# Second norm moved into the first stage, with DMA transposes and a DRAM store; two PSUM banks for the probability product

## The chip, the cores and the metric

The kernel runs on 1 core of one Trainium2 chip. The metric is the device time of an execution in microseconds (us). Engines are named as the profile names them: PE is TensorE's matmuls (PEld its weight loads), DVE is VectorE, ACT is ScalarE, POOL is GpSimd, SP is SyncE, whose queue issues the DMAs here.

## What is computed

One decoder block on x of 4 x 1024 x 512 in float32. Cut to its three parts:

```python
x = x + attn(layernorm(x))          # "attn": p = xn @ in_w.T; h, gate = split(p); gate = silu(gate)
                                    #   h = (causal grouped conv, 4 taps, 8 groups)(h) * gate; residual = h
                                    #   m = silu(layernorm(h) @ fc_w.T + fc_b) @ cproj_w + cproj_b
                                    #   return (m + residual) @ out_w.T
x = x + xattn(layernorm(x), ctx, mask)   # 8 heads, 64 keys: softmax(q k) v, then Wo
x = x + ffn(layernorm(x))           # top-1 router over 8 experts with capacity 512, one shared weight We
```

The norms that feed the three parts are called the first, second and third norm here; the change is about the second.

## The kernel before, in words

PE works on fp16 pairs: each fp32 operand is split into a high and a low half, and a product is three matmuls into one PSUM bank (`product3`, L70 to L72). What a product contracts over has to lie on the partitions, so each normalised row block is transposed.

**First stage** (`a_sp`, `a_pe`, `a_act`, `a_dve`, `a_pool`). Eight tiles t of 512 rows. In a tile, the loop over 8 groups g does the input product for h into bank 0 and for the gate into bank 1 (24 matmuls of 512 columns), and behind these the convolution of group g-1 (18 of 256). For each group ACT and DVE take h out of bank 0 as halves of sums (ACT L815, L819, DVE L906, L908, ACT L822, DVE L917, L922), ACT makes the gate (L826). For group g-1 ACT copies the second tap pair (L832), DVE makes hh (L937 to L943), ACT its high half (L837) and square (L840), DVE the low half (L947), POOL the sums hsum and qsum (L1072, L1077). PE's input product of the next group waits until bank 0 is empty (`p_lo_done` of L908, `d_done` of L906). Behind the groups come the two MLP products and the output products; DVE adds them to the residual in `x1_part` (L990), and that is x1, the input of the second norm. SP stores each tile's x1 to `x1_dram` and loads the next rows of x in its place: `xs` has two halves of 4 sub-blocks of 128 rows.

**The first norm** of the next tile is made during the tile: DVE's `ln_stats` in groups 2 to 5 and `ln_var`, POOL's `ln_factors` (L221, L223) after group 7, then ACT's `normalise_x` for the sub-blocks s = 0 to 3 behind the group loop (L191 normalises to `xf`, L194 makes the high half in `xhl`), POOL's `xt_lo_part` (L198, the low half) and SP's `transpose_x` (two DMA transposes a sub-block, L178) into `xT`. `xf` and `xhl` have two buffers each, so s = 2 and 3 wait for the transposes of s = 0 and 1 (`xt_landed`).

**Between the stages** PE builds the attention's weights from the context (`slot` jobs).

**Second stage** (`b_sp`, `b_pe`, `b_act`, `b_dve`, `b_pool`). 32 sub-blocks of 128 rows go through a pipeline, one step each. In step k the sub-block k-2 gets the second norm (`LN2_AT`), k-3 is transposed on PE into bank 0 (`T2_AT`, four fp32 transposes L1221, then `hi_part` on ACT L1303, `lo_part` on DVE L1423), k-4 gets its scores S (12 matmuls) and softmax, k-6 the probability product PV into bank 3 and the third norm, k-7 its transposes (T3), the router product and the expert product WE, k-8 is finished and stored. The first 4 sub-blocks were normalised and transposed at the end of the first stage already. PE's order in a step is: PT (transposes of the probabilities), T2, S, T3, two small counting matmuls, PV, router, WE. The ring `xr` is the same memory as `xs`; SP loads x1 back into it, one sub-block a step. All orders are written out by hand, and each engine runs its own list in order.

Of the kernel before, what the change touches and what calls it, by code (L numbers as in the profile page):

```python
# [13 lines left out]
P = 128  # L14
# [61 lines left out]
def bass_decoder_kernel(  # L76
# [5 lines left out]
    x1_dram = nc.dram_tensor("x1_scratch", (B * HALVES, P, SUBS, D), F32).ap()  # L82
    out_v = out.rearrange("b (s p) d -> (b s) p d", p=P)

    top = ExitStack()
    with top:
# [58 lines left out]
        xh_done, xl_done, xt_go = sem("xh_done"), sem("xl_done"), sem("xt_go")  # L145
# [16 lines left out]
        out_done, x1_done, x1_stored = sem("out_done"), sem("x1_done"), sem("x1_stored")  # L162

# [7 lines left out]
        def transpose_x(sp, t, s):  # L171

            if s == 0:
                at_least(sp, ipg, GROUPS * t)
            sp.wait_ge(xl_done, SUBS * t + s + 1)
            sp.sem_inc(xt_go, 1)
            for q in range(2):
                sp.dma_start(xT[:, q, :, s * P:(s + 1) * P], xhl[:, s % 2, q, :], transpose=True)\  # L178
                  .then_inc(xt_landed[s % 2], 16)

        def xt_all(eng, t):

            for n in range(2):
                eng.wait_ge(xt_landed[n], XT_PER_TILE * t + XT_PER_TILE)

        def normalise_x(act, t, half, s):
            if s == 0:
                act.wait_ge(nb_done, t + 1)
            at_least(act, xl_done, SUBS * t + s - 1)
            at_least(act, xt_landed[s % 2], XT_PER_TILE * t + 32 * (s // 2))  # L190
            act.activation(xf[:, s % 2, :], xs[:, half, s, :], ACT.Identity, bias=nb[:, s:s + 1],  # L191
                           scale=rs[:, s:s + 1]).then_inc(xn_done, 1)
            act.wait_ge(xn_done, SUBS * t + s + 1)
            act.activation(xhl[:, s % 2, 0, :], xf[:, s % 2, :], ACT.Copy).then_inc(xh_done, 1)  # L194

        def xt_lo_part(pool, t, s):
            pool.wait_ge(xh_done, SUBS * t + s + 1)
# [3 lines left out]
        def ln_stats(dve, t, half, s, b_use):  # L201
            if s == 0:
                dve.wait_ge(x_landed[half], 16 * (b_use + 1))
            dve.bn_stats(bn[:, s, :], xs[:, half, s, :]).then_inc(bn_done, 1)

        def ln_var(dve, t):

            carry(dve, pad_dve[:, :], (bn_done, SUBS * t + SUBS), (xn_done, SUBS * t))
# [3 lines left out]
            dve.wait_ge(mv_done, t + 1)  # L212
# [12 lines left out]
        def residual(pool, t, half):  # L225
            for s in range(SUBS):
                pool.wait_ge(xn_done, SUBS * t + s + 1)
# [93 lines left out]
        def prep_sp(sp):  # L321
# [13 lines left out]
            for s in range(2):  # L335
                transpose_x(sp, 0, s)
# [5 lines left out]
            for s in range(2, SUBS):  # L342
                transpose_x(sp, 0, s)
# [133 lines left out]
        def prep_dve(dve):  # L477
# [10 lines left out]
            dve.memset(ones1[:, :], 1.0).then_inc(p_vec, 1)  # L488
            for s in range(SUBS):
                ln_stats(dve, 0, 0, s, 0)  # L490
# [106 lines left out]
        def a_sp(sp):  # L597
            def tile(b, half, rows):
                t = HALVES * b + half
                for s in range(SUBS):  # L600
                    transpose_x(sp, t + 1, s)

                sp.wait_ge(x1_done, SUBS * t + SUBS)
                sp.dma_start(x1_dram[t], xs[:, half, :, :]).then_inc(x1_stored, 16)
                sp.wait_ge(x1_stored, 16 * t + 16)
                sp.dma_start(xs[:, half, :, :], rows).then_inc(x_landed[half], 16)

            for half in range(HALVES):
                tile(0, half, x_v[1, half])
            with sp.Fori(1, B - 1) as b:  # L610
                for half in range(HALVES):
                    tile(b, half, x_v[b + 1, half])

            tile(B - 1, 0, x1_dram[0])

            kn = "(k p) n -> p k n"
            sp.wait_ge(ipg, TILES * GROUPS)
            sp.dma_start(wq_raw, WqT.rearrange(kn, p=P)).then_inc(landed["wq"], 16)
            sp.dma_start(wo_raw, Wo.rearrange(kn, p=P)).then_inc(landed["wo"], 16)
            for s in range(SUBS):  # L620
                transpose_x(sp, TILES, s)
# [5 lines left out]
            sp.wait_ge(x1_stored, 16 * TILES)  # L627
            sp.dma_start(xs[:, 1, :, :], x1_dram[1]).then_inc(x_landed[1], 16)

        def a_pe(pe):  # L630
            def in_proj(t, g, gate_half):
                o = bank[1 if gate_half else 0]
                if g == 0:
                    at_least(pe, t_done, SUBS * t)
                    if not gate_half:
                        xt_all(pe, t)
# [160 lines left out]
        def a_act(act):  # L797
            def mid_part(t, m):
# [6 lines left out]
                at_least(act, out_done, SUBS * t)  # L805
                act.activation(mT[:, 0, m, :], mm_s[:, m % 2, :], ACT.Copy, scale=MID_SCALE).then_inc(mt_hi, 1)

            def tile(b, half, last=False):
                t = HALVES * b + half
                for g in range(GROUPS + 1):  # L810
# [17 lines left out]
                    if g >= 1:  # L828
# [6 lines left out]
                        if q == 0:  # L835
# [5 lines left out]
                                       scale=1.0 / (P_SCALE * W_SCALE)).then_inc(h_sq, 1)  # L841
                if last:
# [3 lines left out]
                for s in range(SUBS):  # L846
                    normalise_x(act, t + 1, 1 - half, s)
# [5 lines left out]
            for half in range(HALVES):  # L853
                tile(0, half)
# [40 lines left out]
        def a_dve(dve):  # L895
# [97 lines left out]
            def tile(b, half, last=False):  # L993
                t = HALVES * b + half
                for g in range(GROUPS + 1):
# [32 lines left out]
                for s in range(SUBS):  # L1028
                    x1_part(t, half, s)

# [28 lines left out]
        def a_pool(pool):  # L1059
            def tile(b, half, last=False):  # L1060
                t = HALVES * b + half
                for g in range(GROUPS):
                    n = GROUPS * t + g
                    pool.wait_ge(h_done, n + 1)
                    if g == 0:
# [13 lines left out]
                    if g == GROUPS - 1:  # L1079
                        ln_factors(pool, t + 1)  # L1080
# [3 lines left out]
                for s in range(SUBS):  # L1084
                    xt_lo_part(pool, t + 1, s)
                if not last:
                    residual(pool, t + 1, 1 - half)
# [8 lines left out]
            for half in range(HALVES):  # L1096
                tile(0, half)
            with pool.Fori(1, B - 1) as b:
                for half in range(HALVES):
# [21 lines left out]
        bn2, mv2, va2, rs2 = cb_("bn2", [P, 6]), cb_("mv2", [P, 2, 2]), cb_("va2", [P, 2]), cb_("rs2", [P, 2])  # L1121
        bn3, mv3, va3, rs3 = cb_("bn3", [P, 6]), cb_("mv3", [P, 2, 2]), cb_("va3", [P, 2]), cb_("rs3", [P, 2])
        nm2, nb2 = cb_("nm2", [P, 2]), cb_("nb2", [P, 2])
        nm3, nb3 = cb_("nm3", [P, 2]), cb_("nb3", [P, 2])
        xn2, xn3 = cb_("xn2", [P, 2, D]), cb_("xn3", [P, 2, D])
        x2T, x3T = cb_("x2T", [P, 2, 2, KD, P], F16), cb_("x3T", [P, 2, 2, KD, P], F16)
# [10 lines left out]
        T2_B, S_B, PT_B, PV_B, T3_B = bank[0:5]  # L1137
# [9 lines left out]
        bn2_done, mv2_done, va2_done, rs2_done, xn2_done = (sem("bn2_done"), sem("mv2_done"), sem("va2_done"),  # L1147
                                                           sem("rs2_done"), sem("xn2_done"))
        bn3_done, mv3_done, va3_done, rs3_done, xn3_done = (sem("bn3_done"), sem("mv3_done"), sem("va3_done"),
                                                           sem("rs3_done"), sem("xn3_done"))  # L1150
        nm2_done, nb2_done, nm3_done, nb3_done = sem("nm2_done"), sem("nb2_done"), sem("nm3_done"), sem("nb3_done")
        t2_tr, t2_hi, t2_lo = sem("t2_tr"), sem("t2_hi"), sem("t2_lo")
# [16 lines left out]
        LN2_AT, T2_AT, S_AT, PV_AT, WE_AT, Y_AT = 2, 3, 4, 6, 7, 8  # L1169
# [5 lines left out]

        AHEAD = SUBS

        def fresh(j):

            return not isinstance(j, int) or AHEAD <= j < NSUB  # L1180

# [15 lines left out]
        def b_sp(sp):  # L1197
# [3 lines left out]
            sp.dma_start(be_row[:, :], be.partition_broadcast(P)).then_inc(w_landed["be"], 16)  # L1201

            def step(b, k, j):
                y = j(Y_AT)
# [389 lines left out]
```

## Time and profile before

| | us |
|---|---|
| median of 3 runs | 1319.35 (1318.09 to 1319.53) |
| profiled execution | 1320.04 |
| its span, first to last instruction | 1318.2 |
| PE busy | 1279.0 (97%) |
| DVE busy | 810.4 (61%) |
| ACT busy | 571.0 (43%) |
| POOL busy | 519.6 (39%) |

A busy share counts the time in which at least one instruction of the engine is under way. Matmuls overlap in the records, so their pace is the distance of their starts, not their duration. An idle time in brackets on a timeline is the time in which the engine did nothing just before the instruction, and behind it stands what released it.

### The profile page before, as it was taken

Reading aid. Unit: us, or ns where it says so; the run is one execution under the profiler, and the core shown is the slowest. Engines: PE = TensorE matmul, PEld = TensorE weight load, DVE = VectorE, ACT = ScalarE, POOL = GpSimd, SP = SyncE. Lnnn points to the kernel's source line nnn. Section 1 sums busy time; section 2 is a strip of 40 time slices with the busy share of each in tenths; the row PEclk is TensorE's granted clock in tenths of the full one; section 3 lists DMA queues with packets and bytes.
Section 4 is the critical chain, followed back from the end, with each engine's and each line's share of the span. In section 5 each row is a group of like instructions: output and inputs, shape, how many; then the busy total and the mean of one; then the engine's idle time right before and its main releaser. Section 6 shows DMA issues by size and latency. Waiting matters only on the chain. (4 is left out here: it accounts for less than half of the span.)

```text
span 1318.2 us, 20433 instructions
## 1 busy us (share of the span) xinstructions
PE 1279.0 (97%) x7084; PEld 665.0 (50%) x7084; DVE 810.4 (61%) x1980; ACT 571.0 (43%) x1408; POOL 519.6 (39%) x529
## 2 busy tenths in 40 slices
PE   5999999999999999999999999999996999999997
PEld 2455455445545545554554554455453555555553
DVE  5766358427436743733763474285685888888875
ACT  5543234314324422431432343144395666666662
POOL 1324304403421430431243044034205777777764
PEclk9999999999999999999999999999998999999999
DMA  9700110110011011011001101102210111111111
GB/s 329 249 1 1 32 64 1 32 65 1 12 27 58 2 32 66 1 25 68 6 1 32 65 1 32 65 1 78 62 54 9 47 51 59 56 57 57 51 39 41
DMA packets 62742, 63.63 MB, mean 48 GB/s; under 512 B 42544, under 2 KB 43312, under 8 KB 60592
## 3 DMA queue, kind: packets, MB, share of 16 engines
q1 hardware_dynamic: 61776, 62.24, 15.3%
q8 instruction: 58, 0.95, 0.3%
q14 instruction: 44, 0.36, 0.1%
q10 hardware_dynamic: 864, 0.08, 0.0%
HBM read 36.09 MB, written 16.78 MB: 40 GB/s over the span
## 5 line engine op out<-in xcount | busy, mean ns | idle before, releaser
L70 PE MATMUL bank<-xT,in_w 128*128 128x512 f16 x512 | 194.8, 380 | 2.2 <-issue 2.1
L72 PE MATMUL bank<-xT,in_w 128*128 128x512 f16 x512 | 194.7, 380 | 0.0
L71 PE MATMUL bank<-xT,in_w 128*128 128x512 f16 x512 | 194.6, 380 | 0.0
L1072 POOL TENSOR_TENSOR hsum<-hh 128x512 f32<-128x512 f32 x8 | 10.2, 1272 | 316.2 <-DVE hh L943 316.2
L1072 POOL TENSOR_TENSOR hsum<-hsum,hh 128x512 f32<-128x512 f32 x48 | 61.1, 1272 | 175.0 <-DVE hh L943 175.0
L815 ACT ACTIVATE work<-bank 128x512 f16<-128x512 f32 x64 | 37.3, 582 | 170.3 <-PE bank L72 170.3
L837 ACT ACTIVATE hT<-hh 128x512 f16<-128x512 f32 x64 | 40.3, 630 | 140.8 <-DVE hh L943 140.8
L947 DVE SCALAR_TENSOR_TENSOR hT<-hh,hT 128x512 f16<-128x512 f32 x64 | 73.9, 1154 | 44.5 <-ACT hT L837 44.5
L70 PE MATMUL bank<-hT,conv_fc_w 128*128 128x512 f16 x256 | 97.0, 379 | 0.0
L71 PE MATMUL bank<-hT,conv_fc_w 128*128 128x512 f16 x256 | 97.0, 379 | 0.0
L72 PE MATMUL bank<-hT,conv_fc_w 128*128 128x512 f16 x256 | 97.0, 379 | 0.0
L70 PE MATMUL bank<-out_w,hT 128*128 128x512 f16 x256 | 97.0, 379 | 0.0
L71 PE MATMUL bank<-out_w,hT 128*128 128x512 f16 x256 | 97.0, 379 | 0.0
L72 PE MATMUL bank<-out_w,hT 128*128 128x512 f16 x256 | 97.0, 379 | 0.0
L990 DVE SCALAR_TENSOR_TENSOR xs<-bank,xs 128x512 f32<-128x512 f32 x32 | 22.1, 691 | 115.9 <-PE bank L72 115.9
L1322 ACT ACTIVATE ex<-sc,mx 128x64 f32<-128x64 f32 x256 | 85.3, 334 | 11.1 <-DVE mx L1450 10.0
L1077 POOL TENSOR_TENSOR qsum<-qsum,sq 128x512 f32<-128x512 f32 x48 | 82.6, 1720 | 0.0
L191 ACT ACTIVATE xn<-xs,nb,rs 128x512 f32<-128x512 f32 x36 | 29.1, 808 | 122.6 <-DMA xT<-xn 97.5
L72 PEld LDWEIGHTS bank<-xT,in_w 128*128 128x128 f16 x512 | 50.2, 98 | 61.0 <-issue 0.8
L70 PEld LDWEIGHTS bank<-xT,in_w 128*128 128x128 f16 x512 | 50.1, 98 | 58.7 <-issue 3.6
L71 PEld LDWEIGHTS bank<-xT,in_w 128*128 128x128 f16 x512 | 50.2, 98 | 55.5 <-issue 0.8
L70 PE MATMUL bank<-work,conv_fc_w 128*128 128x257 f16 (+1 forms) x256 | 69.7, 272 | 1.5 <-DVE tails L922 1.5
(255 smaller groups left out, 3259.5 us busy)
## 6 DMA issues: line engine op xcount, KB each, us to landing
xs<-in_x_dram SPq DMA_DIRECT2D x8, 1024.0 KB, 5.3
x_scratch<-xs SPq DMA_DIRECT2D x8, 1024.0 KB, 3.9
out_dram<-xs SPq DMA_DIRECT2D x32, 256.0 KB, 2.0
xs<-x_scratch SPq DMA_DIRECT2D x24, 256.0 KB, 3.0
stage<-in_fc_wT_dram SPq DMA_DIRECT2D x2, 1024.0 KB, 9.4
raw<-in_out_wT_dram SPq DMA_DIRECT2D x2, 1024.0 KB, 13.6
raw<-in_cproj_w_dram SPq DMA_DIRECT2D x2, 1024.0 KB, 14.5
stage<-in_in_wT_dram SPq DMA_DIRECT2D x2, 1024.0 KB, 6.9
```

The source lines that it names most:

```text
L70: pe.matmul(out, l_hi, r_hi, start=start and n == 0, stop=False)
L71: pe.matmul(out, l_hi, r_lo, start=False, stop=False)
L72: mm = pe.matmul(out, l_lo, r_hi, start=False, stop=stop and n == last)
L191: act.activation(xf[:, s % 2, :], xs[:, half, s, :], ACT.Identity, bias=nb[:, s:s + 1], scale=rs[:, s:s + 1]).then_inc(xn_done, 1)
L815: act.activation(cv[:, g % 2, 0:2, HALO:HALO + HALF], bank[0][:, :].rearrange("p (i q) -> p q i", q=2), ACT.Copy, scale=P_SCALE / (W_SCALE ...
L837: act.activation(hT[:, 0, q, :], hh[:, q % 2, :], ACT.Copy, scale=H_SCALE / (P_SCALE * W_SCALE)).then_inc(h_hi, 1)
L947: dve.scalar_tensor_tensor(hT[:, 1, g, :], hh[:, g % 2, :], H_SCALE / (P_SCALE * W_SCALE), hT[:, 0, g, :], ALU.mult, ALU.subtract).then_in ...
L990: dve.scalar_tensor_tensor(xs[:, half, s, :], bank[OUT_BANK[s]][:, :], 1.0 / (H_SCALE * W_SCALE), xs[:, half, s, :], ALU.mult, ALU.add).th ...
L1072: pool.tensor_tensor(hsum[:, :], first_h, hh[:, g % 2, :], ALU.add)\
L1077: pool.tensor_tensor(qsum[:, :], first_q, sq[:, g % 2, :], ALU.add)\
L1322: e = act.activation(ex[:, (k - S_AT) % 4, h, :], sc[:, q, h, :], ACT.Exp, scale=-1.0, bias=mx[:, q, h:h + 1], accum_out=su[:, q, h:h + 1])
```

## The change

The second norm moves from the second stage into the first. After `x1_part` of a tile's sub-blocks DVE takes their statistics at once; in the next tile POOL makes the factors, ACT normalises sub-block s in its group loop at g = s, POOL makes the low half of sub-block g-1 at its group g, SP transposes them by DMA into `mT` and stores the tile (1 MB) to a new DRAM tensor `x2t_dram`. The row sets of both norms share one numbering n (2t-1 the first norm's rows of tile t, 2t+2 the second norm's). The next rows of x are loaded only after the fourth normalise, and their statistics move from groups 2 to 5 to groups 5 to 8. The last tile's second norm (`ROWS7`) is made in the second stage's steps 4 to 7. In the second stage SP loads each tile's transposed rows (1 MB) into two buffers in turn; LN2 and T2 are gone, and the bank of T2 becomes the second one of PV.

```diff
         def a_sp(sp):
-            def tile(b, half, rows):
+            def tile(b, half, rows, first=False):
                 t = HALVES * b + half
+                if not first:
+                    sp.wait_ge(x1_done, SUBS * t)
+                    sp.sem_inc(sp_go, 1)
+                    sp.dma_start(x1_dram[t - 1], xs[:, 1 - half, :, :]).then_inc(x1_stored, 16)
+                    for s in range(2):
+                        transpose_x(sp, 2 * t, s, mT)
+                    sp.wait_ge(x1_stored, 16 * t)
+                    sp.sem_inc(sp_go, 1)
+                    sp.wait_ge(xn_done, SUBS * (2 * t) + SUBS)
+                    sp.sem_inc(sp_go, 1)
+                    sp.dma_start(xs[:, 1 - half, :, :], rows).then_inc(x_landed[1 - half], 16)
+                    for s in range(2, SUBS):
+                        transpose_x(sp, 2 * t, s, mT)
+                    xt_all(sp, 2 * t)
+                    sp.sem_inc(sp_go, 1)
+                    sp.dma_start(x2t_dram[t - 1], mT[:, :, :, :]).then_inc(x2t_stored, 16)
+                sp.wait_ge(ipg, GROUPS * t + GROUPS)
+                sp.sem_inc(sp_go, 1)
+
+            def next_rows(t):
                 for s in range(SUBS):
-                    transpose_x(sp, t + 1, s)
-
-                sp.wait_ge(x1_done, SUBS * t + SUBS)
-                sp.dma_start(x1_dram[t], xs[:, half, :, :]).then_inc(x1_stored, 16)
-                sp.wait_ge(x1_stored, 16 * t + 16)
-                sp.dma_start(xs[:, half, :, :], rows).then_inc(x_landed[half], 16)
...
+                    transpose_x(sp, 2 * t + 1, s, xT)
...
         def a_act(act):
...
                         act.activation(sq[:, q % 2, :], hh[:, q % 2, :], ACT.Square,
                                        scale=1.0 / (P_SCALE * W_SCALE)).then_inc(h_sq, 1)
+                    if g < SUBS and not first:
+                        normalise_x(act, 2 * t, 1 - half, g)
...
         def a_dve(dve):
...
-                    if 2 <= g < 2 + SUBS:
-                        ln_stats(dve, t + 1, 1 - half, g - 2, b + half)
-                    if g == 2 + SUBS:
-                        ln_var(dve, t + 1)
                     if g >= 1:
                         h_part(t, g - 1)
                         h_lo_part(t, g - 1)
+                    if g > GROUPS - SUBS and not last:
+                        if g == GROUPS - SUBS + 1:
+                            dve.wait_ge(x_landed[1 - half], 16 * (b + half + 1))
+                        ln_stats(dve, 1 - half, g - GROUPS + SUBS - 1)
+                if not last:
+                    ln_var(dve, 2 * t + 1)
...
                 for s in range(SUBS):
                     x1_part(t, half, s)
+                    dve.wait_ge(x1_done, SUBS * t + s + 1)
+                    ln_stats(dve, half, s)
+                ln_var(dve, rows2_of(t))
...
         def a_pool(pool):
...
+                if not first:
+                    ln_factors(pool, 2 * t)
                 for g in range(GROUPS):
                     n = GROUPS * t + g
                     pool.wait_ge(h_done, n + 1)
+                    if g <= SUBS and g > 0 and not first:
+                        xt_lo_part(pool, 2 * t, g - 1)
...
-        T2_B, S_B, PT_B, PV_B, T3_B = bank[0:5]
+        S_B, PT_B, T3_B = bank[1], bank[2], bank[4]
+        PV_BANK = (bank[3], bank[0])
...
         def b_sp(sp):
...
+            sp.dma_start(x2T[1][:, :, :, :], x2t_dram[1]).then_inc(x2t_landed[1], 16)
+            for q in range(SUBS):
+                transpose_x(sp, ROWS7, q, x2T_last)
+            sp.wait_ge(x1_stored, 16 * TILES)
+            sp.dma_start(xs[:, 1, :, :], x1_dram[1]).then_inc(x_landed[1], 16)
...
         def b_pe(pe):
...
-                if fresh(t):
-                    pe.wait_ge(xn2_done, t - AHEAD + 1)
-                    at_least(pe, t2_lo, t - AHEAD)
-                    transpose4(T2_B, xn2[:, (k - T2_AT) % 2, :], t2_tr)
...
-                    at_least(pe, x2_done, p)
-                    product3(pe, PV_B[:, :], pairs(prT[:, (k - PV_AT) % 2], batch_of(vw_w, pb_), PAIRS))\
+                    at_least(pe, x2_done, p - 1)
+                    product3(pe, PV_BANK[(k - PV_AT) % 2][:, :], pairs(prT[:, (k - PV_AT) % 2], batch_of(vw_w, pb_), PAIRS))\
...
         def b_act(act):
...
+                if real(s) and s < SUBS:
+                    normalise_x(act, ROWS7, 1, s)
...
         def b_pool(pool):
...
+                if real(s):
+                    slot = (k - S_AT) % RING
+                    lb = b if k >= S_AT else b - 1
+                    if lb > 0:
+                        pool.wait_ge(x1_landed[slot], 16 * lb)
+                    elif s % SUBS == 0:
+                        pool.wait_ge(x_landed[s // SUBS], 16 * (B + 1))
+                    r = xr[:, slot, :]
                     pool.tensor_tensor(r, r, bo_row[:, :], ALU.add).then_inc(bo_done, 1)
...
+                if real(s) and s < SUBS:
+                    xt_lo_part(pool, ROWS7, s)
```

## Rows read from the trace of the kernel before

**Rows 1.** The page, part 1: busy time, share of the span, instructions.

```profile
PE 1279.0 (97%) x7084; PEld 665.0 (50%) x7084; DVE 810.4 (61%) x1980; ACT 571.0 (43%) x1408; POOL 519.6 (39%) x529
```

**Rows 2.** Windows: length, busy time of each engine, granted clock, DMA.

```profile
300.00:400.00 100.00, 100.00 (x523) 51.39 (x521) 51.20 (x106) 32.29 (x61) 33.20 (x25) 1.00 0.09 23
...
1150.00:1200.00 50.00, 49.98 (x325) 26.97 (x324) 42.46 (x153) 32.58 (x119) 38.06 (x53) 1.00 0.18 56
```

**Rows 3.** Timeline of ACT, groups 1 to 3 of a tile: start, duration, instruction.

```profile
409.35 0.58 ACT L815 ACTIVATE work<-bank 128x512 f16<-128x512 f32 x1
...
411.01 0.58 ACT L826 ACTIVATE gate<-bank 128x512 f32<-128x512 f32 x1
412.84 0.47 ACT L832 ACTIVATE work<-bank,conv_bs 128x256 f32<-128x256 f32 x1 [1.25 <-PE bank L72]
415.45 0.63 ACT L837 ACTIVATE hT<-hh 128x512 f16<-128x512 f32 x1 [2.13 <-DVE hh L943]
...
416.51 0.58 ACT L815 ACTIVATE work<-bank 128x512 f16<-128x512 f32 x1
```

**Rows 4.** Timeline of DVE, POOL and PE, same tile.

```profile
396.83 0.42 DVE L906 TENSOR_TENSOR work<-bank,work 128x256 f32<-128x256 f32 x1 [2.72 <-ACT work L819]
...
410.57 0.75 DVE L908 SCALAR_TENSOR_TENSOR work<-bank,work 128x256 f16<-128x256 f32 x2
...
415.55 1.27 POOL L1072 TENSOR_TENSOR hsum<-hh 128x512 f32<-128x512 f32 x1 [41.32 <-DVE hh L943]
...
419.80 0.38 PE L70 MATMUL bank<-xT,in_w 128*128 128x512 f16 x1
```

**Rows 5.** Timeline of ACT, POOL and SP: the first norm's normalise, two tiles.

```profile
123.54 0.81 ACT L191 ACTIVATE xn<-xs,nb,rs 128x512 f32<-128x512 f32 x1 [3.14 <-POOL nb L223]
124.92 0.80 ACT L191 ACTIVATE xn<-xs,nb,rs 128x512 f32<-128x512 f32 x1
137.11 0.81 ACT L191 ACTIVATE xn<-xs,nb,rs 128x512 f32<-128x512 f32 x1 [10.73 <-DMA xT<-xn]
...
131.98 2.27 POOL L198 TENSOR_TENSOR xn<-xn 128x512 f16<-128x512 f32 x2
...
133.23 11.80 SPq L178 DMA_TRANSPOSE xT<-xn  x8
...
357.38 13.61 SPq L178 DMA_TRANSPOSE xT<-xn  x8
...
361.73 0.81 ACT L191 ACTIVATE xn<-xs,nb,rs 128x512 f32<-128x512 f32 x1 [11.06 <-DMA xT<-xn]
```

**Rows 6.** Timeline of PE in a step of the second stage.

```profile
1152.67 0.38 PE L72 MATMUL bank<-conv_fc_w,prT 128*128 128x512 f16 x1
...
1153.06 0.18 PE L70 MATMUL bank<-wg_w,x3T 128*128 128x8 f16 x1
...
1156.39 0.60 PE L1221 MATMUL bank<-ident,xn 128*128 128x128 f32 x4
...
1156.83 0.38 PE L70 MATMUL bank<-in_w,x2T 128*128 128x512 f16 x1
```

**Rows 7.** Timeline of DVE in the same step.

```profile
1152.32 0.68 DVE L1423 SCALAR_TENSOR_TENSOR x3T<-bank,x3T 128x512 f16<-128x512 f32 x1
...
1153.58 0.68 DVE L1475 SCALAR_TENSOR_TENSOR xs<-bank,xs 128x512 f32<-128x512 f32 x1
```

**Rows 8.** Timeline of PE and windows (as rows 2) where PE waited longest.

```profile
1014.34 0.61 PE L70 MATMUL bank<-conv_fc_w,prT 128*128 128x512 f16 x1 [4.18 <-DVE prT L1423]
...
1012.00:1016.00 4.00, 1.66 (x4) 0.58 (x5) 3.92 (x10) 0.83 (x2) 0.55 (x1) 0.50 0.00 0
1016.00:1020.00 4.00, 4.00 (x24) 1.75 (x23) 2.53 (x4) 3.51 (x17) 1.46 (x2) 0.66 0.01 2
```

**Rows 9.** The page's DMA issues (count, size, us to landing); POOL's timeline in step 8.

```profile
xs<-x_scratch SPq DMA_DIRECT2D x2, 1024.0 KB, 4.9
...
1027.45 1.27 POOL L1369 TENSOR_TENSOR xs<-xs,bo_row 128x512 f32<-128x512 f32 x1 [1.35 <-ACT xn L1297]
```

More of the change, by code:

```diff
@@ L162, in bass_decoder_kernel @@
         out_done, x1_done, x1_stored = sem("out_done"), sem("x1_done"), sem("x1_stored")
+        x2t_stored = sem("x2t_stored")
+        x2t_landed = [sem(f"x2t_landed{n}") for n in range(2)]
         OUT_BANK = [6, 7, 2, 3]
@@ L168, in bass_decoder_kernel @@
         XT_PER_TILE = 16 * 2 * SUBS // 2
-        def transpose_x(sp, t, s):
-            if s == 0:
[L174 to L190, printed above, removed]
+        def rows_of(t):
+            return max(2 * t - 1, 0) if isinstance(t, int) else 2 * t - 1
+        def rows2_of(t):
+            return 2 * t + 2 if not isinstance(t, int) or t < TILES - 1 else 2 * t + 1
+        def transpose_x(sp, n, s, dst):
+            sp.wait_ge(xl_done, SUBS * n + s + 1)
+            sp.sem_inc(sp_go, 1)
+            for q in range(2):
+                sp.dma_start(dst[:, q, :, s * P:(s + 1) * P], xhl[:, s % 2, q, :], transpose=True)\
+                  .then_inc(xt_landed[s % 2], 16)
@@ L191, in normalise_x, with xt_all @@
+        def xt_all(eng, n):
+            for q in range(2):
+                eng.wait_ge(xt_landed[q], XT_PER_TILE * n + XT_PER_TILE)
+        def normalise_x(act, n, half, s):
+            if s == 0:
+                act.wait_ge(nb_done, n + 1)
+            at_least(act, xl_done, SUBS * n + s - 1)
+            at_least(act, xt_landed[s % 2], XT_PER_TILE * n + 32 * (s // 2))
             act.activation(xf[:, s % 2, :], xs[:, half, s, :], ACT.Identity, bias=nb[:, s:s + 1],
                            scale=rs[:, s:s + 1]).then_inc(xn_done, 1)
-            act.wait_ge(xn_done, SUBS * t + s + 1)
+            act.wait_ge(xn_done, SUBS * n + s + 1)
@@ L335, in prep_sp @@
             for s in range(2):
-                transpose_x(sp, 0, s)
+                transpose_x(sp, 0, s, xT)
             sp.wait_ge(p_whi, FC_N)
@@ new lines, in tile @@
+                sp.wait_ge(ipg, GROUPS * t + GROUPS)
+                sp.sem_inc(sp_go, 1)
+            def next_rows(t):
+                for s in range(SUBS):
+                    transpose_x(sp, 2 * t + 1, s, xT)
+            tile(0, 0, None, first=True)
+            next_rows(0)
+            tile(0, 1, x_v[1, 0])
+            next_rows(1)
+            with sp.Fori(1, B - 1) as b:
+                tile(b, 0, x_v[b, 1])
+                next_rows(HALVES * b)
+                tile(b, 1, x_v[b + 1, 0])
+                next_rows(HALVES * b + 1)
@@ L805, in mid_part, with tile @@
                 at_least(act, out_done, SUBS * t)
+                at_least(act, x2t_stored, 16 * t)
                 act.activation(mT[:, 0, m, :], mm_s[:, m % 2, :], ACT.Copy, scale=MID_SCALE).then_inc(mt_hi, 1)
-            def tile(b, half, last=False):
+            def tile(b, half, first=False, last=False):
                 t = HALVES * b + half
@@ L845, in tile @@
                         att_hi(act, n)
-                for s in range(SUBS):
-                    normalise_x(act, t + 1, 1 - half, s)
+                else:
+                    for s in range(SUBS):
+                        normalise_x(act, 2 * t + 1, 1 - half, s)
                 for m in range(KD):
@@ L852, in a_act @@
             prep_over(act)
-            for half in range(HALVES):
-                tile(0, half)
+            tile(0, 0, first=True)
+            tile(0, 1)
             with act.Fori(1, B - 1) as b:
@@ L1059, in a_pool, with tile @@
         def a_pool(pool):
-            def tile(b, half, last=False):
+            def tile(b, half, first=False, last=False):
                 t = HALVES * b + half
+                if not first:
+                    ln_factors(pool, 2 * t)
                 for g in range(GROUPS):
@@ L1078, in tile @@
                         .then_inc(q_sum, 2 if g == 1 else 1)
-                    if g == GROUPS - 1:
-                        ln_factors(pool, t + 1)
+                    if g == GROUPS - 1 and not last:
+                        ln_factors(pool, 2 * t + 1)
                 pool.wait_ge(vd_done, t + 1)
                 pool.tensor_tensor(r2[:, :], vd[:, :], mhalf[:, :], ALU.pow).then_inc(ln2_r, 1)
-                for s in range(SUBS):
-                    xt_lo_part(pool, t + 1, s)
                 if not last:
+                    for s in range(SUBS):
+                        xt_lo_part(pool, 2 * t + 1, s)
                     residual(pool, t + 1, 1 - half)
@@ L1095, in a_pool @@
             prep_over(pool)
-            for half in range(HALVES):
-                tile(0, half)
+            tile(0, 0, first=True)
+            tile(0, 1)
             with pool.Fori(1, B - 1) as b:
```

121 lines of the change are left out of this document (49 added, 72 removed).

## Prediction

> **What bounds the kernel now.** I read the page first: TensorE is busy for 97% of the span, the next engine, VectorE, for 61% [rows 1]. A share over the whole span hides stages, so the table by windows came next. In the first stage (300 to 400 us) PE is busy for all 100 us at full granted clock, in the second (1150 to 1200 us) for 49.98 of 50 [rows 2]. So both long stages run at PE's pace: the change gains what PE instructions it removes, and loses every microsecond for which another engine comes late for PE. The timeline of one group of the first stage shows how much room there is. A group (one `g`: two input products and the convolution of the group before) takes 7.16 us, the distance of two ACT instructions at L815 [rows 3]. ACT's order in a group is L815, L819, L822, L826 for group g, then L832, L837, L840 for group g-1, and L815 of the next group follows L840 at once [rows 3]. From the start of L815 at 409.35 to the end of DVE's L908 at 410.57 + 0.75 it takes 1.97 us until bank 0 is empty [rows 3, 4]. The next input product into that bank starts at 419.80 - 7.16 = 412.64 [rows 4]. ACT thus has about 1.3 us to spare in a group, no more.
>
> **The change part by part, second stage.** Four transposes per step go (the T2 ones, for 28 of 32 sub-blocks). They start at 1156.39 and the S product behind them at 1156.83 [rows 6]: 0.435 us a step. In the first two of the 28 steps PE isn't the bound, so 26 x 0.435 = 11.3 us. With them go two DVE passes, one ACT copy, one ACT normalise and two POOL factors a step. They lie beside PE's work and are worth nothing of themselves, but one shortens a wait: the router product starts at 1153.06 although the matmul ahead of it started at 1152.67 and the ones of its run are 0.215 apart, because DVE's low half of x3T runs from 1152.32 to 1153.00 [rows 6, 7]. PE loses 0.39 - 0.215 = 0.17 there. DVE without the x2T low half gets there some 0.45 earlier, so the wait goes: 24 x 0.17 = 4.1 in the steps of the steady part. The two banks for the probability product are worth nothing: DVE has emptied the single one at 1153.58 + 0.68 = 1154.26 [rows 7], and the next such product comes a step (9.5 us) after the one that started before 1152.67. Sum of the second stage: -15.4, between -11 and -17 (from no wait removed to 28 steps with 0.17 each).
>
> **First stage, what is hidden.** For tiles 1 to 7 the second norm's statistics, factors, four normalises, four low halves, eight transposes, a 1 MB store and a 1 MB load are put in. DVE's last statistics and the variance stand between the last x1 add and the next tile's L906. There DVE idles 2.72 us waiting for ACT [rows 4], and one more pass of about 0.7 (as its other 512-column passes [rows 7]) and five small instructions fit, so 0; without that cover they would cost up to 2 us a tile. The store and the load lie on SP and on nearly idle DMA engines. The load of the next input rows now waits for the fourth normalise, and DVE first needs it at g = 5, some 8 us after it lands by the schedule below: 0. A normalise is two ACT instructions, 124.92 - 123.54 = 1.38 us [rows 5]. The first (s = 0, after L826 of group 0) falls into ACT's idle time. The second (s = 1, after group 0's L840) moves L815 of group 2 from 409.35 to 410.73; the bank is empty at 412.70 against 412.64, which the next stall swallows.
>
> **First stage, what is not hidden.** The third and the fourth normalise (s = 2, 3) reuse the buffers of s = 0 and 1, so ACT waits in its queue for the DMA transposes of those. These are issued by SP after POOL's low half, and POOL makes the low half of s = 0 only when group 1's hh is done, of s = 1 only when group 2's is. So the issue is no earlier than ACT's own arrival. In numbers, on the tile that starts at 393.3: POOL starts at 415.55 (where it now starts hsum) [rows 4]; its low half takes 2.27 / 2 = 1.14; SP follows within 0.1; and from the first transpose to ACT's release it takes 137.11 - 133.23 = 3.88 us in the old place in the first tile, and 361.73 - 357.38 = 4.35 in the slowest of the eight [rows 5]. ACT is released at 420.68, where it would have started L815 of group 3 at 416.51 [rows 3]. Behind the wait on ACT's queue stand the 1.38 us normalise and then that L815: 422.06, bank 0 empty at 424.03, PE's next input product at 424.1 in place of 419.80. PE loses 4.3 us, since it has nothing else in its order. The second wait has the same anatomy. ACT's L826 comes 1.66 after L815 and L832 0.58 after that; L832 to L837 is 2.61 [rows 3], and POOL follows within 0.1. POOL's second start is 422.06 + 1.66 + 0.58 + 2.61 + 0.10 = 427.01, which is 11.46 after the first; PE's groups want 7.16, so the second loss is 4.3 again. Per tile 8.6, over seven tiles 60.2 us. With 4.35 for each wait it is 7 x 2 x 0.47 more, 67; the 3.88 is the low end.
>
> **The clock.** A wait of 4.18 us of PE was followed by a granted clock of 0.50 from 1012 to 1016 and 0.66 from 1016 to 1020, the 1.2 GHz level for about 6.7 us, of which PE worked some 4.5 [rows 8]. That costs half of 4.5, 2.2 us. After the first stall of a tile such a stretch falls into the time before the second and costs nothing; after the second it costs between 0 and 2.2. I take the middle, 1.1 x 7 = 7.7, with 0 and 15 as ends.
>
> **Between the stages.** The last tile's norm moves into steps 4 to 7 of the second stage, and the 1 MB reload of its half of xs is now behind its last transposes on SP. POOL waits for it at sub-block 4's bo add, with gbe, the third norm's factors and the probability scaling queued behind. That add starts at 1027.45 now; a 1 MB load lands in 4.9 [rows 9]. By ACT's and POOL's order the last low half ends about 1025.2, two transposes are issued by 1027.7, so landing is about 1032.7, 5 us late. A step of lead takes off about one: 4 us, between 0 (covered) and 8 (no lead, and the clock falls).
>
> **Sum.** Profiled execution: 1320.04 us, of which the span is 1318.2. 1320.0 + 60.2 + 7.7 + 4.0 - 15.4 = 1376.5. The median of the runs is 0.7 below the profiled one: 1375.8, so 1376.
>
> **Rivals.**
> A, the new work hides and the kernel gets faster. ACT's 1.3 us to spare is spent on the normalise itself, so the wait costs from the point on where a landing comes after 416.5, when ACT arrives. If the transposes had landed by then in every tile, none of the 60.2 and 7.7 remains: 1376 - 68 = 1308. For it speaks that the normalise of s = 0 stands some 15 us ahead of that of s = 2. Against it: the issue hangs on POOL's queue, which waits for hh of group 1, and that is done 1.1 us before ACT arrives. Chance 0.08. The Trainium skill (DMA: Bandwidth & Descriptors, Rules for kernel authors) advises to issue a DMA early, compute, and wait late, so that its fixed cost overlaps; by that rule the two groups between the normalises would cover the 3.88 us and the time would be A's. The old place speaks against it: ACT waited there 10.73 us [rows 5], with the normalise early and the issue late.
> B, only one wait per tile ends on PE's path, because ACT catches up between them: POOL's second start is then not 11.46 after the first but near 7.16. Half of 60.2 and the clock's 7.7 stay: 1376 - 30 = 1346. Against it speaks that POOL's second low half needs L832 and L837, which stand behind the blocked instruction. Chance 0.08.
> C, both stalls cost clock: after the first, PE at 1.2 GHz needs so long for its two input products and the convolution that these, and no more ACT, set the second one's end. Then each of the 14 stalls costs 2.2: 1376 - 7.7 + 14 x 2.2 = 1399. For it speaks the low stretch that lasted 6.7 us [rows 8]; against it that PE's 7.16 us of work have 11.46 to fit in, and 4.5 us of it at half pace add only 2.2. Chance 0.10.
>
> **How the numbers follow.** The forecast has 0.72, A 0.08, B 0.08, C 0.10, and 0.02 is left for no change (half of what A needs). With all low ends the forecast is 1319.3 + 60 + 0 + 0 - 17 = 1362, with all high ends 1319.3 + 67 + 15 + 8 - 11 = 1398. A range from 1357 to 1402 takes in the forecast and C, 0.82. Faster and slower are counted from 0.2%, about what a measurement of this kernel can tell from no change. Faster: A, 0.08; same 0.02; slower: the rest, 0.90.
>
> **What would show it.** Right: in the groups g = 3 and 4 of tiles 1 to 7 PE idles about 4.3 us twice, released by DVE's L908, with ACT's xn waiting for the transposes just ahead; a group pitch of 7.16 elsewhere; steps of about 8.9 us in the second stage, with no wait ahead of the router product; a POOL wait for xs near the ninth step. Wrong: no ACT wait of some microseconds inside a group, or one that ends with PE still busy; a step that stays at 9.5 because DVE or the chain through POOL sets it.

## The result and the profile after

The changed kernel takes 1382.6 us (median of 4 runs, 1380.78 to 1385.61) against 1319.44 for the kernel before beside it: a ratio of 1.0483, 95% interval 1.0463 to 1.0504, slower by 63 us. The profiled span is 1381.1, 62.9 more than the 1318.2 of before.

The busy times on the page, part 1, answer to [rows 1]:

```profile
PE 1290.3 (93%) x6972; PEld 659.0 (48%) x6972; DVE 795.0 (58%) x1889; ACT 574.5 (42%) x1408; POOL 540.1 (39%) x515
```

PE has 112 instructions fewer (28 x 4 transposes), and yet it is busy for longer: part of its matmuls ran at the 1.2 GHz level. No engine came near PE's share. Of the 62.9 us, PE is idle for 51.6 more (1381.1 - 1290.3 against 1318.2 - 1279.0) and busy for 11.3 more. To find the gaps I cut both traces at two matmuls that both kernels have, the end of the last matmul of the first score product S and the start of the third expert product WE. The timelines of PE, the kernel before first and then the changed one (start, duration, instruction; the last line of each is a WE 25 steps later):

```profile
989.41 0.38 PE L72 MATMUL bank<-in_w,xT 128*128 128x512 f16 x1
...
1038.53 0.38 PE L70 MATMUL bank<-we_w,x3T 128*128 128x512 f16 x1
...
1277.80 0.38 PE L70 MATMUL bank<-we_w,x3T 128*128 128x512 f16 x1
```

```profile
1053.94 0.38 PE L72 MATMUL bank<-in_w,xT 128*128 128x512 f16 x1
...
1115.88 0.38 PE L70 MATMUL bank<-we_w,x3T 128*128 128x512 f16 x1
...
1340.77 0.38 PE L70 MATMUL bank<-we_w,x3T 128*128 128x512 f16 x1
```

| stretch | before | after | difference | forecast |
|---|---|---|---|---|
| first stage: to the end of the first S | 989.79 | 1054.32 | +64.5 | +67.9 |
| between the stages: to the third WE | 48.74 | 61.56 | +12.8 | +4.0 |
| second stage: from there to the end | 279.67 | 265.22 | -14.4 | -15.4 |

The sum is +62.9. The kernel before spent 113.37 us on its first tile, where nothing had changed, and the changed one 111.68; counted from the start of the second tile, the first stage got longer by 66.0 (886.80 against 820.79).

**First stage.** Two groups of tile t = 3, on the timelines of ACT, POOL, DVE and PE (they answer to [rows 3, 4]; L200 is `normalise_x`, L207 the low half, L841, L863 and L937 are the old L815, L837 and L908):

```profile
430.72 0.63 ACT L863 ACTIVATE hT<-hh 128x512 f16<-128x512 f32 x1 [2.13 <-DVE hh L972]
431.25 0.61 ACT L866 ACTIVATE sq<-hh 128x512 f32<-128x512 f32 x1
435.92 0.81 ACT L200 ACTIVATE xn<-xs,nb,rs 128x512 f32<-128x512 f32 x1 [4.05 <-DMA mT<-xn]
...
437.30 0.58 ACT L841 ACTIVATE work<-bank 128x512 f16<-128x512 f32 x1
...
447.25 0.81 ACT L200 ACTIVATE xn<-xs,nb,rs 128x512 f32<-128x512 f32 x1 [4.06 <-DMA mT<-xn]
...
448.64 0.58 ACT L841 ACTIVATE work<-bank 128x512 f16<-128x512 f32 x1
...
430.85 1.16 POOL L207 TENSOR_TENSOR xn<-xn 128x512 f16<-128x512 f32 x1 [18.76 <-DVE hh L972]
...
442.17 1.16 POOL L207 TENSOR_TENSOR xn<-xn 128x512 f16<-128x512 f32 x1 [7.26 <-DVE hh L972]
...
438.52 0.75 DVE L937 SCALAR_TENSOR_TENSOR work<-bank,work 128x256 f16<-128x256 f32 x2
...
439.33 0.61 PE L70 MATMUL bank<-xT,in_w 128*128 128x512 f16 x1 [3.99 <-DVE work L937]
...
450.67 0.39 PE L70 MATMUL bank<-xT,in_w 128*128 128x512 f16 x1 [2.50 <-DVE work L937]
```

This is the chain of the forecast. POOL's low half starts at 430.85, ACT is released 5.07 later (forecast 5.13) at 435.92, L841 follows at 437.30, DVE empties the bank, and PE's input product starts at 439.33 after 3.99 us of nothing. POOL's second low half needs what stands behind the blocked instruction, so it comes 11.32 after the first (forecast 11.46), 4.16 over the group's 7.16. The seven changed tiles repeat it: the view of the waits (us in total, times, longest) has

```profile
ACT xn L200 <- DMA mT<-xn: 56.9, 14, 4.3
...
PE bank L70 <- DVE work L937: 43.9, 15, 4.0
```

so ACT waits 14 times for some 4 us. PE's own gaps are 3.96 to 4.02 for the first wait of a tile and only 1.17 to 2.50 for the second. Why the second looks smaller is seen in the table by windows (columns as [rows 2]: length, busy times of PE, PEld, DVE, ACT, POOL, granted clock, DMA share, GB/s):

```profile
300.00:400.00 100.00, 93.66 (x491) 48.41 (x490) 51.96 (x105) 37.56 (x70) 37.70 (x29) 0.98 0.16 43
...
440.00:442.00 2.00, 2.00 (x6) 0.74 (x5) 1.86 (x4) 0.00 (x0) 0.00 (x0) 0.50 0.00 0
452.00:454.00 2.00, 2.00 (x11) 0.94 (x10) 1.21 (x3) 0.62 (x2) 0.49 (x1) 1.00 0.46 178
576.00:578.00 2.00, 2.00 (x6) 0.76 (x5) 1.68 (x5) 0.27 (x1) 0.00 (x0) 0.50 0.94 364
818.00:820.00 2.00, 2.00 (x6) 0.69 (x5) 1.64 (x6) 0.40 (x2) 0.00 (x0) 0.50 0.98 380
...
1108.00:1112.00 4.00, 1.95 (x8) 1.28 (x9) 1.51 (x3) 1.89 (x3) 3.92 (x7) 0.50 0.33 99
1112.00:1116.00 4.00, 4.00 (x24) 1.75 (x23) 2.42 (x9) 2.76 (x16) 2.99 (x4) 0.65 0.10 32
```

After the first gap PE works at the 1.2 GHz level (0.50 from 440 to 442) and spends part of the second wait on that slow work. The second wait costs the schedule the same 4.16. After the second gap the clock stays at 1.00 in this tile (452 to 454). It fell after the second gap in two of the seven tiles, t = 4 and t = 6 (0.50 at 576 and at 818).

**One gap that no step had.** At the start of the next tile, t = 4, on the timelines of DVE and PE:

```profile
531.03 0.16 DVE L221 TENSOR_SCALAR va<-mv 128x4 f32<-128x4 f32 x1
535.71 0.06 DVE L930 MEMSET work<- 128x6 uint32 x1 [4.51 <-issue]
...
536.92 0.39 PE L70 MATMUL bank<-xT,in_w 128*128 128x512 f16 x1 [2.35 <-DVE work L937]
```

DVE waits 4.51 us for nothing that the profile shows, PE loses 2.35, and the clock falls behind it (0.50 from 538 to 541). Between L221 and L930 DVE's list has the one jump back of its loop over b. The kernel before has a shorter wait of the same kind there, and PE does not wait:

```profile
508.60 0.06 DVE L901 MEMSET work<- 128x6 uint32 x1 [2.39 <-issue]
509.05 0.42 DVE L906 TENSOR_TENSOR work<-bank,work 128x256 f32<-128x256 f32 x1 [0.39 <-ACT work L819]
```

**Between the stages**, on the timelines of SP, POOL and PE (L1238 is the 1 MB reload of half of `xs`, L1246 the next tile's transposed rows, L1409 the bo add, the old L1369 of [rows 9]):

```profile
1094.76 2.50 SPq L187 DMA_TRANSPOSE x2T_last<-xn  x2
1097.31 0.58 SPq L1238 DMA_DIRECT2D xs<-x_scratch  x1
1098.01 0.37 SPq L1246 DMA_DIRECT2D xT<-x2t_scratch  x1
...
1104.56 1.26 POOL L1409 TENSOR_TENSOR xs<-xs,bo_row 128x512 f32<-128x512 f32 x1 [8.67 <-DMA xs<-x_scratch]
...
1109.99 1.12 PE L1263 MATMUL bank<-ident,xn 128*128 128x128 f32 x4 [6.61 <-ACT xn L1337]
```

The reload is issued at 1097.31 and has landed by 1104.56, 7.2 us instead of the 4.9 of [rows 9]; POOL waits 8.67 for it, and PE, which has the third norm behind that add, 6.61. Then it works at the 1.2 GHz level (0.50 and 0.65 from 1108 to 1116 above).

**Second stage.** A step takes (1340.77 - 1115.88) / 25 = 8.996 us, before it took (1277.80 - 1038.53) / 25 = 9.571: 0.575 less. The wait ahead of the router product [rows 6] is gone. PE and DVE in one step:

```profile
1160.34 0.38 PE L72 MATMUL bank<-conv_fc_w,prT 128*128 128x512 f16 x1
1160.56 0.17 PE L70 MATMUL bank<-wg_w,x3T 128*128 128x8 f16 x1
...
1159.52 0.68 DVE L1465 SCALAR_TENSOR_TENSOR x3T<-bank,x3T 128x512 f16<-128x512 f32 x1
```

0.22 lies between the two starts where it was 0.39, since DVE's low half ends at 1160.20.

### The profile page after: what moved, and what is told of

Read it like the earlier page. It is cut to its first block and busy times, and to the rows that moved or that the text cites. A ratio compares the mean times of both kernels' runs of the same rounds, so it can differ in the third digit from the quotient of the medians.

```text
span 1381.1 us, 20263 instructions
## 1 busy us (share of the span) xinstructions
PE 1290.3 (93%) x6972; PEld 659.0 (48%) x6972; DVE 795.0 (58%) x1889; ACT 574.5 (42%) x1408; POOL 540.1 (39%) x515
## 5 line engine op out<-in xcount | busy, mean ns | idle before, releaser
L70 PE MATMUL bank<-xT,in_w 128*128 128x512 f16 x512 | 202.5, 395 | 46.0 <-DVE work L937 43.9
L207 POOL TENSOR_TENSOR xn<-xn 128x512 f16<-128x512 f32 x64 | 74.6, 1170 | 330.4 <-DVE hh L972 263.3
L72 PE MATMUL bank<-xT,in_w 128*128 128x512 f16 x512 | 201.6, 394 | 0.0
L71 PE MATMUL bank<-xT,in_w 128*128 128x512 f16 x512 | 201.6, 394 | 0.0
L200 ACT ACTIVATE xn<-xs,nb,rs 128x512 f32<-128x512 f32 x64 | 51.6, 807 | 162.6 <-DMA xT<-xn 78.5
L841 ACT ACTIVATE work<-bank 128x512 f16<-128x512 f32 x64 | 37.3, 583 | 163.3 <-PE bank L72 163.3
L70 PEld LDWEIGHTS bank<-xT,in_w 128*128 128x128 f16 x512 | 51.7, 101 | 112.2 <-DVE work L937 49.8
L1110 POOL TENSOR_TENSOR hsum<-hsum,hh 128x512 f32<-128x512 f32 x48 | 70.3, 1465 | 82.9 <-DVE hh L972 82.9
L863 ACT ACTIVATE hT<-hh 128x512 f16<-128x512 f32 x64 | 40.3, 630 | 142.6 <-DVE hh L972 142.6
L935 DVE TENSOR_TENSOR work<-bank,work 128x256 f32<-128x256 f32 x64 | 26.9, 420 | 123.2 <-ACT work L845 123.0
L228 POOL TENSOR_TENSOR rs<-va,mhalf 128x4 f32<-128x4 f32 x16 | 16.3, 1018 | 204.7 <-DVE va L221 169.3
L72 PEld LDWEIGHTS bank<-xT,in_w 128*128 128x128 f16 x512 | 51.6, 101 | 65.8 <-issue 9.3
L71 PEld LDWEIGHTS bank<-xT,in_w 128*128 128x128 f16 x512 | 51.7, 101 | 59.5 <-issue 8.3
```

Of the source, the lines that this page charges most:

```text
L70: pe.matmul(out, l_hi, r_hi, start=start and n == 0, stop=False)
L71: pe.matmul(out, l_hi, r_lo, start=False, stop=False)
L72: mm = pe.matmul(out, l_lo, r_hi, start=False, stop=stop and n == last)
L841: act.activation(cv[:, g % 2, 0:2, HALO:HALO + HALF], bank[0][:, :].rearrange("p (i q) -> p q i", q=2), ACT.Copy, scale=P_SCALE / (W_SCALE ...
L863: act.activation(hT[:, 0, q, :], hh[:, q % 2, :], ACT.Copy, scale=H_SCALE / (P_SCALE * W_SCALE)).then_inc(h_hi, 1)
L935: dve.tensor_tensor(dif[:, :], tokens[:, 0, :], dif[:, :], ALU.subtract).then_inc(d_done, 1)
```

## The experiments

The theory: the two ACT waits cost all of the first stage, because POOL makes the low halves a group late. The rivals: a single wait costs nearly as much as two (PE catches up), the second norm's work costs by itself, or the second stage's two banks matter. The edits are against the changed kernel, those of experiments 6 and 7 each on top of the experiment before.

**1. The low half one group earlier.** POOL makes the low half of sub-block g at its group g, behind the hh that it waits for anyway.

```diff
-                    if g <= SUBS and g > 0 and not first:
-                        xt_lo_part(pool, 2 * t, g - 1)
+                    if g < SUBS and not first:
+                        xt_lo_part(pool, 2 * t, g)
```

> The changed kernel with one edit: POOL makes the low half of sub-block s at its group g = s, one group earlier, so the transposes are issued some 7 us earlier and ACT's waits for them should be over before ACT arrives. Theory (the two waits for the transposes make the first stage's loss): PE's gaps of about 4.0 us ahead of the input products of groups 4 and 5 go; what stays is at most 0.1 to 0.2 us per normalise, since 1.38 us is a little more than ACT's 1.3 us to spare. 1382.6 - 7 x 8.3 = 1324, between 1318 and 1330. Rival 1 (the loss is the added work itself, 5.5 us of ACT and 4.6 us of POOL per tile, with DVE slowed by POOL): the work is unchanged, so most of the loss stays, 1365 or more.

Measured: 1318.68 us (1317.84 to 1320.33, 10 runs), ratio to the kernel before 1.0001 (0.9991 to 1.0010). The time is at the low end of the expected range, which counted the two waits and no clock. What the waits cost in the first stage is gone. On the timelines of POOL, ACT and PE:

```profile
407.46 1.16 POOL L207 TENSOR_TENSOR xn<-xn 128x512 f16<-128x512 f32 x1 [11.59 <-DVE hh L972]
...
415.03 0.61 ACT L866 ACTIVATE sq<-hh 128x512 f32<-128x512 f32 x1
415.55 0.80 ACT L200 ACTIVATE xn<-xs,nb,rs 128x512 f32<-128x512 f32 x1
...
416.92 0.58 ACT L841 ACTIVATE work<-bank 128x512 f16<-128x512 f32 x1
...
411.78 0.39 PE L70 MATMUL bank<-xT,in_w 128*128 128x512 f16 x1
...
418.95 0.39 PE L70 MATMUL bank<-xT,in_w 128*128 128x512 f16 x1
```

ACT's third normalise follows L866 at once, with no wait for `mT`, and PE's input products are 7.17 apart, the old pace. The normalise, which puts L841 back by 1.37, costs nothing that shows. The first S ends at 992.15, 2.36 after that of the kernel before; the loop's gap is there still, 2.65 in this run. So 63.9 us of the changed kernel hang on one group's delay of POOL's low half.

**2. Only the first low half earlier.** The low half of s = 0 is made at g = 0, the other three stay late; one of the two waits should remain.

```diff
-                    if g <= SUBS and g > 0 and not first:
-                        xt_lo_part(pool, 2 * t, g - 1)
+                    if g != 1 and g <= SUBS and not first:
+                        xt_lo_part(pool, 2 * t, max(g - 1, 0))
```

> The changed kernel with the low half of sub-block 0 alone made one group earlier; the others as they are. Theory: one of the two waits per tile goes, the other keeps its 4.2 us, and what its clock stretch costs is no longer hidden behind a second wait: the run without both waits plus 7 x 4.2 plus 0 to 15, so 1352 to 1367 if that run is at 1323. Rival 2 (the waits overlap: the second takes what the first leaves): 1375 to 1383, as now. Rival 1 (added work): as now.

Measured: 1363.78 us (1363.03 to 1364.56), ratio 1.034 (1.0323 to 1.0357). The view of the waits shows seven waits in place of 14, and the timeline of PE one gap a tile:

```profile
ACT xn L200 <- DMA mT<-xn: 28.3, 7, 4.1
...
443.43 0.61 PE L70 MATMUL bank<-xT,in_w 128*128 128x512 f16 x1 [4.10 <-DVE work L937]
```

The one wait costs 1363.78 - 1318.68 = 45.1 us, 6.4 a tile: 4.1 of idle PE and 2.3 of low clock behind it, in which no second wait hides. The time is 0.7 us above the expected range if that starts from the measured 1318.68 (1348 to 1363). Both waits cost 62.7 or 9.0 a tile: from the start of the second tile to the end of the first S the changed kernel takes 886.80, experiment 1 takes 824.12. So the second wait adds only some 2.5 a tile to the first. The waits are not additive, though each delays ACT by 4.16: the second one's idle time swallows the slow clock's loss of the first.

**3. One bank for the probability product.**

```diff
-        PV_BANK = (bank[3], bank[0])
+        PV_BANK = (bank[3], bank[3])
...
-                    at_least(pe, x2_done, p - 1)
+                    at_least(pe, x2_done, p)
```

> The changed kernel with one bank for the probability product, as before the change, and the wait for it to be emptied. Theory (the second bank is worth nothing, since the bank is emptied microseconds ahead of the next product): 1382.6 within the runs' scatter of 0.3%, and steps of 9.0 us in the second stage as with two. Rival: the second bank makes part of the 0.57 us by which a step has become shorter than the 9.57 before, so steps of 9.1 to 9.4 and 3 to 10 us more.

Measured: 1380.2 us (1379.58 to 1381.29), ratio 1.0464 (1.0447 to 1.0481), which overlaps the changed kernel's interval, and a step of 8.996 us as with two banks. The second bank is worth nothing.

**4. The reload in parts.** The last tile's half of `xs` comes back in four loads of 256 KB, each behind the transposes of its sub-block, in place of one of 1 MB behind all of them.

```diff
             for q in range(SUBS):
                 transpose_x(sp, ROWS7, q, x2T_last)
-            sp.wait_ge(x1_stored, 16 * TILES)
-            sp.dma_start(xs[:, 1, :, :], x1_dram[1]).then_inc(x_landed[1], 16)
+                sp.wait_ge(x1_stored, 16 * TILES)
+                sp.dma_start(xs[:, 1, q, :], x1_dram[1, :, q, :]).then_inc(x1b_landed[q], 16)
...
-                    elif s % SUBS == 0:
-                        pool.wait_ge(x_landed[s // SUBS], 16 * (B + 1))
+                    elif s >= SUBS:
+                        pool.wait_ge(x1b_landed[s - SUBS], 16)
+                    elif s == 0:
+                        pool.wait_ge(x_landed[0], 16 * (B + 1))
```

> The changed kernel with the reload of the second half of xs after the first stage in four parts of 256 KB, each issued behind the transposes of its own sub-block, in place of one of 1 MB behind the last. Theory (the one wait of POOL for that load, 8.7 us, makes the loss between the stages): the wait goes, PE's gap of 6.6 us near the ninth step goes, and the time from the end of the first score product to the third expert product falls from 61.6 us by 5 to 8; 1375 to 1378 in all. Rival: the loss there comes from the four normalises and low halves in steps 4 to 7, and the time falls by less than 3.

Measured: 1371.8 us (1370.03 to 1375.2), ratio 1.0402 (1.0382 to 1.0422). POOL's timeline at the place of the 8.67 us wait:

```profile
1094.33 1.27 POOL L1398 TENSOR_TENSOR bias<-stage,maskb 128x512 f32<-128x512 f32 x1
1095.56 1.26 POOL L1412 TENSOR_TENSOR xs<-xs,bo_row 128x512 f32<-128x512 f32 x1
```

The add follows the instruction ahead of it, and PE's gap of 6.61 is gone. From the end of the first S to the third WE it takes 52.13 us in place of 61.56: the reload cost 9.4, of which 6.6 is the gap; the rest fits the low clock behind it. The medians differ by 10.8, and both figures are more than was expected. Another 1.6 of it lies behind the steady steps: from the third WE to the end it takes 263.65 in place of 265.26, with a step of 8.996 in both; why was not tried. Of the 12.8 between the stages 3.4 remain. The stretch moves with where the low clock falls: with the same code there it took 59.73 and 58.37 in experiments 1 and 2, where the changed kernel has 61.56.

**5. Both repairs together** (the edits of 1 and 4).

> The changed kernel with both edits: the low halves one group earlier, and the reload of the second half of xs in four parts. Theory (the waits for the transposes and the wait for that reload are separate losses): their savings add, 1318.7 - 9.4 = 1309, between 1306 and 1313, so faster than the kernel before by 0.5 to 1%. Rival: with the first stage undisturbed, something else stands behind POOL's wait and the second edit brings less than 4 us: 1315 or more.

Measured: 1308.31 us (1307.72 to 1310.05), ratio 0.9921 (0.9908 to 0.9935): the intent of the change, without its two stalls, is faster than the kernel before. The savings add as expected: 1308.31 against 1309, and 9.1 us of the difference to experiment 1 lie between the stages (59.73 to 50.62). The loop's gap is left, on the timelines of DVE and PE:

```profile
510.66 0.06 DVE L931 MEMSET work<- 128x6 uint32 x1 [4.51 <-issue]
...
511.88 0.39 PE L70 MATMUL bank<-xT,in_w 128*128 128x512 f16 x1 [2.51 <-DVE work L938]
```

**6. The same with DVE's loop written out**, which tests whether the 4.51 is the loop's jump back.

```diff
-            with dve.Fori(1, B - 1) as b:
+            for b in range(1, B - 1):
                 for half in range(HALVES):
                     tile(b, half)
```

> The run before this one with DVE's loop over the two middle batches written out, the other engines' loops left as they are. Theory: the one gap of 2.5 us at the start of the fifth tile is DVE's jump back, which was covered until DVE got the second norm's statistics and variance ahead of it. The gap goes and with it 2.4 to 3.5 us (the gap and half of a stretch at the lower clock). Rival: the gap is another engine's jump or a wait, and stays.

Measured: 1305.61 us (1304.17 to 1306.11), ratio 0.9894 (0.9879 to 0.9909), 2.7 less than experiment 5 on the same chip. DVE at that place:

```profile
506.93 0.16 DVE L222 TENSOR_SCALAR va<-mv 128x4 f32<-128x4 f32 x1
507.04 0.06 DVE L931 MEMSET work<- 128x6 uint32 x1
508.72 0.42 DVE L936 TENSOR_TENSOR work<-bank,work 128x256 f32<-128x256 f32 x1 [1.62 <-ACT work L846]
```

The idle time for "issue" is gone, DVE has 1.62 us to spare, and PE has no gap there. The first S ends at 989.90, the kernel before has 989.79. Counted from the start of the second tile it is 821.53 us against 820.79: with the low half early and no jump, the second norm of seven tiles costs the first stage 0.7 us. On the page and in the windows of this kernel PE is back at the level of [rows 1, 2]:

```profile
PE 1264.4 (97%) x6972; PEld 653.0 (50%) x6972; DVE 797.9 (61%) x1889; ACT 573.5 (44%) x1408; POOL 541.2 (41%) x515
...
300.00:400.00 100.00, 100.00 (x518) 50.71 (x516) 55.70 (x119) 36.52 (x68) 37.84 (x30) 1.00 0.18 51
```

**7. Without the last tile's second norm in steps 4 to 7.**

```diff
-                transpose_x(sp, ROWS7, q, x2T_last)
...
-                        rows = x2T_last[:, :, :, q * P:(q + 1) * P]
+                        rows = x2T[1][:, :, :, q * P:(q + 1) * P]
...
-                if real(s) and s < SUBS:
-                    normalise_x(act, ROWS7, 1, s)
...
-                if real(s) and s < SUBS:
-                    xt_lo_part(pool, ROWS7, s)
```

> The run before this one without the last tile's second norm in steps 4 to 7: its factors, normalises, low halves and transposes are left out, and the last four sub-blocks take other rows, so their output is not the reference's. It prices that norm's work at its place. Theory: of the 12.8 us lost between the stages the reload made 9.4, and the work in these steps the other 3.4: 2.5 to 4.5 us less than the run before. Rival: the work lies beside PE's waits for the pipeline to fill and costs nothing, less than 1 us.

Measured: 1302.96 us (1301.24 to 1303.4), ratio 0.9873 (0.9857 to 0.9888), 2.65 less than experiment 6. From the end of the first S to the third WE it takes 46.99 us against 50.59 there: the last tile's norm costs 3.6 in that stretch. The whole differs by less, since in this trace the first stage, which the edit does not touch, ends 0.83 later (990.73). PE's waits in the stretch are 2.09, 2.46, 0.71 and 4.80 long, where experiment 6 has 3.34, 0.78, 2.88, 0.72 and 5.13.

## Why the prediction was right and where it was not

- **The bound.** Both long stages ran at PE's pace, as the prediction took it: experiment 6 has 100.00 of 100 us with the second norm in, and the changed kernel loses where another engine is late.
- **The two waits, +60.2.** Right in place, chain and size: ACT's release 5.07 after POOL's start (5.13), POOL's pitch 11.32 (11.46), so 4.16 a wait against 4.3, and 7 x 2 x 4.16 = 58.2. Its sign, that PE idles about 4.3 us twice in a tile, held for the first wait alone: ahead of the second PE idled 1.17 to 2.50, as slow work filled the rest. The lever of the first stage is POOL's order: one group earlier, and all of it is gone (experiment 1).
- **The clock, +7.7.** Mis-sized, inside its ends of 0 and 15. What is left of the 66.0 from the second tile on, after 58.2 and the loop's 2.35, is 5.4, where the middle, 1.1 a tile, made 7.7. The windows show why: it fell after the second gap in two tiles of seven. Some of the 5.4 belongs to the loop's gap, behind which it fell too.
- **DVE's statistics at the tile's end, 0.** They do fit under the 2.72 of [rows 4] at the starts of tiles 1 to 7 but one; at that of t = 3, where the row is from, 1.30 of it is left. At the start of t = 4 the cover was not 2.72: the loop's jump back lay there already, 2.39 us in the kernel before with 0.39 of waiting for ACT behind it, and the prediction read another tile's start. "Without that cover they would cost up to 2 us a tile" was the bound; 2.35 was the loss, once, and experiment 6 gets it back.
- **Between the stages, +4.0, between 0 and 8: the step that failed.** It was +12.8. The place and the queue were right (POOL's bo add behind the reload, the reload behind the last transposes), but the term was mis-sized twice. The landing took 7.2 us in place of 4.9, and the issue came 1.4 us after POOL was ready for the add (1097.31 against 1104.56 - 8.67) where the forecast had 0.25; so POOL came 8.67 late instead of 5. That left PE 6.61 idle where a step of lead was to leave 4, and with the low clock it is 9.4 (experiment 4). And the last tile's norm itself, which the prediction moved into these steps without a price, is worth 3.6 (experiment 7). These two account for the 12.8 (9.4 + 3.6 = 13.0), but that they agree so closely is luck: with the same code the stretch differs by up to 3 us between runs.
- **The second stage, -15.4.** It was -14.4: 25 steps of 0.575. The transposes and the router's wait went at nearly their price (0.435 + 0.17 = 0.605 a step), and in their place came no new wait. The second bank's 0 held (experiment 3).
- **The rivals.** A, all hidden, needs the landing before ACT arrives; in the changed kernel it came 4 us later. Experiment 1 makes A's condition true and takes 1318.68, not A's 1308: the stretch between the stages (8.8 over its forecast) and the loop stay. The Trainium skill (DMA: Bandwidth & Descriptors, Rules for kernel authors) has the same precept: issue early, wait late. Experiment 1 agrees with it, with ACT's 56.9 us of waits for `mT` gone; the changed kernel had moved the normalise early and left the issue late. B, one wait only, falls: the waits came 14 times. But its thought, that the two waits do not add, holds in part: the second costs 2.5 a tile beyond the first (experiment 2). C, clock lost after both gaps because PE's slow work sets the second one's end, falls too: PE still idled ahead of the second product in every tile, released by DVE behind ACT, and in five tiles the clock stayed at 1.00 behind it.

The errors partly offset each other: the clock and the two waits were 4.2 too high and the kernel before lost 1.5 in its first tile, which makes 5.7; the stretch between the stages 8.8 and the loop 2.3 were too low, the second stage's gain 1.0 too high. The sum, 56.5, came out 6.4 below the measured 62.9, and the time, 1382.6, inside the range.

## What to carry to other kernels

When work is moved ahead to hide a DMA, move everything that leads up to the issue: here the normalise went early, but POOL's low half one group too late, and in-order queues made two waits of 4 us in each of seven tiles out of it, 64 us in all with the clock. Price a stall by the chain through all queues, then look whether the next stall is already swallowing the clock's loss; here two stalls in a row cost 9.0 us a tile and one alone 6.4. Cover that was read at one tile's start must be read at the loop's own seam too, and work that is pushed into a pipeline's ramp needs a price even where it hides in the steady state.

## What the runs showed of the hardware

- DVE's jump back in its loop showed as 2.39 us of idle time for "issue" in the kernel before and 4.51 in the changed one and in experiment 5; written out, there is none. Why it grew with the same loop was not tried.
- A 1 MB load landed after 7.2 us where [rows 9] had 4.9. Another 1 MB load was issued 0.7 us behind it; that they shared the engines is argued, not shown.
- A wait of PE of 4.1 us alone cost 6.4 us with the clock's fall (experiment 2); as the first of a pair it cost its 4.16, since the slow work went into the second wait.
